# Two kernel-similarity layers through DRAM: attention split by batch between the value blocks, both kernel matrices staged side by side, and a new order of SP's stores, loads and waits

## What was changed

Attention on the pair before is issued by batch: k0, k1, then v0, v1, then k2, k3, then v2, v3, and VectorE and ScalarE take the matching places in their lists. The two kernel matrices of a pair are transposed into two halves of `turned`, and the second transpose no longer waits for the write of the first. SP issues the stores of the pair before around the second reading of the norms, then the block loads of a later pair; the first kernel matrix is written and read back ahead of the wait for the stores and the load of `s`.

```diff
@@ -766,10 +766,11 @@
 VALUES = ("v0", "v1", "v2", "v3")
 ATTEND = ("k0", "k1", "k2", "k3")
 BEGIN = VALUES + ("l0", "l2", "l1", "l3", "g0", "g2", "g1", "g3")
-FULL = ATTEND + BEGIN
-TURNOVER = ATTEND + VALUES + ("a0", "a1", "a2", "a3", "b0", "c0", "c1", "b1", "b2", "b3",
+BETWEEN = ("k0", "k1", "v0", "v1", "k2", "k3", "v2", "v3")
+FULL = BETWEEN + BEGIN[len(VALUES):]
+TURNOVER = BETWEEN + ("a0", "a1", "a2", "a3", "b0", "c0", "c1", "b1", "b2", "b3",
                               "l0", "l2", "d0", "d1", "l1", "l3", "o0", "o1", "o2", "o3", "g0", "g2", "g1", "g3")
-SHORT = ATTEND + VALUES
+SHORT = BETWEEN
 
 
 def halves(names):
@@ -989,7 +990,8 @@
                 for quarter in range(P // BLOCK):
                     of = slice(BLOCK * quarter, BLOCK * (quarter + 1))
                     sp.dma_start(turned_blocks(k_dram[b], quarter),
-                                 turned[of, 0:NC * C].rearrange("s (r x) -> s r x", r=P // BLOCK)).then_inc(k_out, 16)
+                                 turned[of, NC * C * b:NC * C * (b + 1)].rearrange(
+                                     "s (r x) -> s r x", r=P // BLOCK)).then_inc(k_out, 16)
                 sp.wait_ge(k_out, BLOCK_LOADS * (B * u + b + 1))
                 sp.dma_start(kT[:, b].rearrange("p q x t -> p (q x t)"), k_dram[b]).then_inc(kT_loaded[b], 16)
 
@@ -1008,17 +1010,19 @@
                 norms_back(u, 0)
                 half_back(u, 1)
                 norms_out(u, 1)
+                if previous is not None:
+                    store(u - 1, previous, 0)
+                norms_back(u, 1)
+                if previous is not None:
+                    store(u - 1, previous, 1)
                 if following is not None:
 
                     sp.wait_ge(xT_ready, ND * u + 2 * ND)
                     operands.load_blocks(sp, following)
-                norms_back(u, 1)
+                swap_kernel(u, 0)
                 if previous is not None:
-                    for b in range(B):
-                        store(u - 1, previous, b)
                     sp.wait_ge(y_stored, START + 16 * B * u)
                 sp.dma_start(s[:], pair_rows(pair)).then_inc(xres_loaded, 16)
-                swap_kernel(u, 0)
                 if "b3" in names:
                     sp.wait_ge(ring_free, order.filled("b3"))
                     operands.load_vo(sp, layer + 1)
@@ -1178,19 +1182,21 @@
                 if before:
                     kernel_high(u - 1, 1)
                 halves_out(1, 1)
+                highs("v0")
                 if before:
                     normalise(u - 1, 0)
-                highs("v0")
+                highs("v1")
                 exps(0)
+                highs("v2")
                 if before:
                     normalise(u - 1, 1)
-                highs("v1", "v2", "v3")
+                highs("v3")
                 if "a0" in names:
                     for name in ("a0", "a1", "a2", "a3", "b0", "b1", "b2", "b3"):
                         half_product_high(order, name)
-                highs("l0")
+                highs("l0", "l2")
                 exps(1)
-                highs("l2", "l1", "l3", "o0", "o1", "o2", "o3", "g0", "g2", "g1", "g3")
+                highs("l1", "l3", "o0", "o1", "o2", "o3", "g0", "g2", "g1", "g3")
                 kernel_high(u, 0)
                 if "a0" in names:
                     layer_scalars(layer + 1)
@@ -1353,11 +1359,9 @@
                 def kernel_transposed(b):
 
                     dve.wait_ge(k_ready, BC * u + NC * (b + 1))
-                    if b > 0:
-                        dve.wait_ge(k_out, BLOCK_LOADS * (B * u + b))
-                    else:
+                    if b == 0:
                         dve.wait_ge(half_out, BLOCK_LOADS * (B * u + B))
-                    at = turned[:, 0:NC * C].rearrange("p (r m c t) -> p c m r t", r=P // BLOCK, c=NC, m=NC, t=BLOCK)
+                    at = turned[:, NC * C * b:NC * C * (b + 1)].rearrange("p (r m c t) -> p c m r t", r=P // BLOCK, c=NC, m=NC, t=BLOCK)
                     for c in range(NC):
                         nc.vector.transpose(at[:, c], t_l[:, NC * b + c].rearrange(
                             "p (m r t) -> p m r t", m=NC, t=BLOCK)).then_inc(k_turned, 1)
@@ -1445,13 +1449,14 @@
                 if before:
                     residual(u - 1, 1, order)
                     row_moments(u - 1, 0)
-                    attended(u - 1, 1, order)
                 lows("v0")
                 whole_gram(0)
                 lows("v1")
+                if before:
+                    attended(u - 1, 1, order)
                 scaled_adjacency(0)
+                lows("v2")
                 cosines(0)
-                lows("v2")
                 gaussians(0)
                 normalisers(0)
                 lows("v3")
@@ -1600,11 +1605,11 @@
                 for i in range(NC, BC):
                     for k in LATEST:
                         half_gram(i, k)
-                if names is not BEGIN:
-                    for b in range(B):
+                for b in range(B):
+                    if names is not BEGIN:
                         attend(u - 1, b, order)
-                for i in range(BC):
-                    values(i)
+                    for i in range(NC * b, NC * (b + 1)):
+                        values(i)
                 if "a0" in names:
                     whole_products(order, layer + 1)
                 projections("l0", "l2")
```

## The program it belongs to

```python
def _layernorm(x, axis=-1, eps=1e-05):
    m = jnp.mean(x, axis=axis, keepdims=True)
    v = jnp.var(x, axis=axis, keepdims=True)
    return (x - m) / jnp.sqrt(v + eps)

def _L2_gnn_ref(h, causal_mask, W_lang, W_grav, W_V, W_O, gate_logit, log_sigma):
    z_l = jnp.einsum('bnd,ed->bne', h, W_lang)
    z_g = jnp.einsum('bnd,ed->bne', h, W_grav)
    v = jnp.einsum('bnd,ed->bne', h, W_V)
    zn = z_l / jnp.maximum(jnp.linalg.norm(z_l, axis=-1, keepdims=True), EPS)
    A_l = jnp.maximum(jnp.einsum('bnd,bmd->bnm', zn, zn), 0.0) * not_eye
    sq = jnp.sum(z_g * z_g, axis=-1, keepdims=True)
    d2 = jnp.maximum(sq + jnp.swapaxes(sq, -1, -2) - 2.0 * jnp.einsum('bnd,bmd->bnm', z_g, z_g), 0.0)
    sigma = jnp.exp(log_sigma)
    A_g = jnp.exp(-d2 / (2.0 * sigma * sigma)) * not_eye
    K_l = _row_stochastic_causal(A_l, causal_mask)   # A * mask / max(row sum, 1e-8); the mask is adj
    K_g = _row_stochastic_causal(A_g, causal_mask)
    w_l = jax.nn.sigmoid(gate_logit)
    K = w_l * K_l + (1.0 - w_l) * K_g
    out = jnp.einsum('bnm,bmd->bnd', K, v)
    return jnp.einsum('bnd,ed->bne', out, W_O)

x = _layernorm(x + _L0_gnn_ref(x, L0_gnn_wq, L0_gnn_wk, adj, L0_gnn_bm), axis=-1)
x = _layernorm(x + _L1_gnn_ref(x, adj, adj, L1_gnn_bias), axis=-1)
x = _layernorm(x + _L2_gnn_ref(x, adj, L2_gnn_W_lang, ...), axis=-1)
x = _layernorm(x + _L3_gnn_ref(x, adj, L3_gnn_W_lang, ...), axis=-1)
```

## Baseline

| | |
|---|---|
| time, median of 3 | 2028.36 us (2018.42 to 2030.8) |
| the profiled execution's own time | 2031.01 us |
| its span, mean granted clock | 2029.2 us, 0.973 |
| PE busy | 1848.5 us (91%) |
| DVE busy | 1529.5 us (75%) |
| ACT busy | 916.4 us (45%) |
| POOL busy | 712.7 us (35%) |
| share of the 16 DMA engines (queue q1) | 49.6% |
| HBM traffic | 168.63 MB read, 100.73 MB written |

### Its profile

One profiled execution on the slowest core, in us unless ns is written; L12 is line 12 of the kernel. 1 busy time (PEld: TensorE's weight loads), 2 busy tenths in 40 slices (PEclk: granted clock), 3 DMA queues, 4 the chain that ended last, 5 costly groups with the idle time before them and its releaser, 6 DMA issues.

```text
span 2029.2 us, 32123 instructions
## 1 busy us (share of the span) xinstructions
PE 1848.5 (91%) x9048; PEld 1526.7 (75%) x9048; DVE 1529.5 (75%) x4568; ACT 916.4 (45%) x1914; POOL 712.7 (35%) x685
## 2 busy tenths in 40 slices
PE   6999999999899999989998999998999999998895
PEld 6999999995677777777777777776777777776773
DVE  6888888885577777777777776587877777777676
ACT  4787787774233433433333343343433333333332
POOL 5788888882122232222222221222322222222221
PEclk9999999999999999999999999999999999999997
DMA  2332333362455565555556556356555555656534
GB/s 85 105 114 104 123 114 104 123 211 70 120 140 135 129 141 148 146 134 139 150 146 155 134 131 167 85 153 152 134 139 131 149 145 139 154 146 152 134 115 129
DMA packets 440761, 269.98 MB, mean 133 GB/s; under 512 B 288363, under 2 KB 362859, under 8 KB 440716
## 3 DMA queue, kind: packets, MB, share of 16 engines
q1 hardware_dynamic: 440716, 269.43, 49.6%
HBM read 168.63 MB, written 100.73 MB: 133 GB/s over the span
## 4 chain that ended last, share of the span: by engine, by line
SPq 22%; DMA 22%; PE 17%; DVE 8%; issue 5%; ACT 1%; DVEq 0%; ACTq 0%; POOL 0%; POOLq 0%
SPq L93 12%; DMA half_blocks<-l_turned 9%; PE wide L1577 8%; DMA out_x<-l_s 7%; DMA kernel_blocks<-l_turned 6%; DVE l_turned L1350 4%; SPq L971 4%; PE l_ring L1540 3%; PE l_ring L1544 3%; SPq L985 2%; SPq L991 2%; PE l_ring L1523 1%; DVE l_uT L1216 1%; PE l_ring L1498 1%; SPq L998 1%
## 5 line engine op out<-in xcount | busy, mean ns | idle before, releaser
L1062 POOL TENSOR_TENSOR l_kT<-l_kT 128x512 fp32r<-128x512 f32 x64 | 82.4, 1288 | 974.3 <-ACT l_kT L1135 974.3
L1498 PE MATMUL l_ring<-l_wvo,l_xT 128*128 128x512 f32 x1536 | 353.9, 389 | 1.0 <-DVE l_s L1289 1.0
L1498 PEld LDWEIGHTS l_ring<-l_wvo,l_xT 128*128 128x128 f32 x1536 | 288.1, 188 | 61.7 <-DVE l_s L1289 1.9
L1099 ACT ACTIVATE l_uT<-l_ring 128x512 fp32r<-128x512 f32 x256 | 145.0, 593 | 364.7 <-PE l_ring L1544 364.6
L1540 PE MATMUL l_ring<-l_xT,l_wg 128*128 128x512 f32 x640 | 188.0, 426 | 121.5 <-DVE l_uT L1216 121.3
L1540 PEld LDWEIGHTS l_ring<-l_xT,l_wg 128*128 128x128 f32 x640 | 118.3, 196 | 180.2 <-DVE l_uT L1216 159.1
L1577 PE MATMUL wide<-l_uT,l_xT 128*128 128x512 f32 x1024 | 249.5, 403 | 0.0
L1577 PEld LDWEIGHTS wide<-l_uT,l_xT 128*128 128x128 f32 x1024 | 203.0, 198 | 45.7
L1216 DVE TENSOR_TENSOR l_uT<-l_ring,l_uT 128x512 fp32r<-128x512 f32 x256 | 166.2, 676 | 75.4 <-ACT l_uT L1099 71.7
L1141 ACT ACTIVATE l_s<-l_s,l_nmr,l_rstd 128x512 f32<-128x512 f32 x128 | 96.9, 805 | 223.8 <-POOL l_nmr L1057 223.8
L1498 PE MATMUL l_ring<-l_v,l_kT 128*128 128x512 f32 x768 | 181.4, 392 | 17.6 <-issue 17.0
(11 more groups left out here) (146 smaller groups left out, 3298.3 us busy)
## 6 DMA issues: line engine op xcount, KB each, us to landing
l_x_tr<-out_x SPq DMA_DIRECT2D x128, 256.0 KB, 6.8
half_blocks<-l_turned SPq DMA_DIRECT2D x256, 128.0 KB, 2.7
l_halfT<-half_blocks SPq DMA_DIRECT2D x64, 512.0 KB, 4.7
l_s<-out_x SPq DMA_DIRECT2D x32, 1024.0 KB, 5.2
out_x<-l_s SPq DMA_DIRECT2D x64, 512.0 KB, 4.3
a_x_in<-in_x SPq DMA_DIRECT2D x32, 512.0 KB, 3.2
a_x_res<-in_x SPq DMA_DIRECT2D x32, 512.0 KB, 4.0
out_x<-a_yout SPq DMA_DIRECT2D x32, 512.0 KB, 2.8
```

Source lines behind the costliest of these rows:

```text
L1062: nc.gpsimd.tensor_tensor(lo, kT[:, b].rearrange("p q x t -> p x q t"), hi.bitcast(F32), ALU.subtract).then_inc(kT_ready, 1)
L1099: nc.scalar.activation(target(name, par)[HI], ring[:, order.bank(name)], ACT.Copy).then_inc(hi_ready, 1)
L1498: ins = nc.tensor.matmul(ring[:, bank], lhs(l, k), rhs(r, k), start=(n == 0), stop=(n == 3 * len(ks) - 1))
```

## Forecast, written ahead of the run

TensorE was taken to set the pace, with one open wait a turn. 3.6 us of waiting less about 1, plus 1 of clock, less 0.3: about 3.4 us over 32 turns, 110 us; 2028 to 1918 us, range 1882 to 1962.

## Timing with the edit

New time over old: 0.911, so faster.

The changed kernel took 1850.24 us (median of 4 runs, 1848.36 to 1851.95), the kernel before 2029.58 us beside it. The ratio is 0.911, with a 95% interval of 0.905 to 0.917. The forecast was 1918 us and 1882 to 1962; the gain was 179 us and not 110.

A forecast was written before the change was run, and what follows sets the result against it.

The forecast's parts named there:

- a stop of TensorE behind VectorE's last low parts: In the layers: TensorE sets the pace, with one open wait each turn for a bank VectorE's low parts free, 3.6 us.
- the stores and the first kernel write, moved ahead: In SP's list: counted only under what is given back, with block loads about 5 us later and tighter kernel swaps.
- the 2.95 us a turn that VectorE stood for the write: At the second transpose: with the tile's second half free, it no longer waits for the first write; 2.95 us gone.
- 1.0 us for the norm rows: In SP's list: norm rows issued ahead of the block loads end VectorE's wait for them; 1.0 us a turn gone.
- 0.3 us lost to tighter kernel swaps: At the kernel matrices' swaps: they get tighter, perhaps 0.3 us a turn given back.
- the new order of attention and values only spreads VectorE's residuals: In attention: the new order of attend and values adds no work, only spreads VectorE's residuals; no gain in the sum.
- 1 us of waiting at the last projection: At g3: about 1 us a turn remains, as combine and transposes still precede l3's low part.
- The block loads do start later in the turn: In SP's list: block loads start about 5 us later, as the second store waits for a normalise now after v2.
- read as 3.6 from a shorter one: TensorE's wait for VectorE's low parts: 31.8 us in 8.8 turns, taken as 3.6 us a turn.
- 2.1 us of slowed matmuls and small gaps, forecast as 1: Behind TensorE's wait: matmuls run slower, so the stall is also paid in clock, about 1 us more a turn.
- the forecast's 40.5: TensorE's undisturbed turn: 176 matmuls at 0.23 us each, 40.5 us, against 45.65 us between two turns' grams.
- The other side named: SP becomes the limit, its transposes starting about 1 us later: 2055 us; chance of slower by over 1% 0.03.

## Afterwards

### Why the prediction was right in kind and wrong in size and cause

**The main cause is SP's new order.** With it alone, the staging and the attention order left as they were, the kernel took 0.924 of the time before (1881.0 against 2032.6 us): 7.6 of the 8.9 points of the whole change. With the whole change but SP's order put back it took 0.955. Before, SP issued the block loads first, stood 8.7 us over them, then read the norm rows back, stored, stood 4.8 us until the stores had landed, and only then wrote the first kernel matrix. VectorE, in one turn, waited 1.1 us for the norm rows and 3.4 us for that write, and TensorE stopped behind it. In the new order the stores fly while SP waits for the norms and issues the loads. The reading back of the first kernel matrix, which can only follow its write, is issued 36.6 us after the start of the turn's half grams (SP's order alone) instead of 41.5 us, ahead of VectorE's second transpose, which no longer waits.

**That a stop of TensorE behind VectorE's last low parts bounds each turn was right.** TensorE waited 43.5 us in 500 us before, and 0.3 us after.

**The step that failed: the stores and the first kernel write, moved ahead, were put down as a cost.** The prediction gave the staging the 2.95 us a turn that VectorE stood for the write, gave SP's order 1.0 us for the norm rows, and gave the rest of SP's order nothing but 0.3 us lost to tighter kernel swaps. Its two gains can be run by themselves: with the staging, and only the norm rows read ahead of the block loads, the kernel took 1944.1 against 2030.4 us, 2.7 us a turn. With the stores and the first kernel write moved ahead as well it took 1883.8 us on the same chip, another 1.9 us a turn, which had stood in the forecast as a loss. The new attention order then brought it to 1850.2 us (beside 2029.6), 1.0 us a turn that the forecast put at nothing. These are the means over 32 turns, and add up to 5.6.

**That the staging removes the stop was wrong too.** With the staging alone the kernel took 0.957 of the time before, half of the gain. The wait for the write fell away, but the norm rows stayed tied to SP's block loads, and VectorE's wait for them grew from 0.9 to 2.6 us a turn. A wait's length in the profile was not its worth: a second one stood in series behind the same queue. And once SP's order is new, the staging is worth nothing by itself (0.928 with it, 0.924 without, intervals that overlap). Together with the attention order, which brings VectorE to the transpose earlier, it seems to pay: the whole change without the staging took 0.921 instead of 0.911 (on different chips, the intervals just touching), and TensorE waited 15.5 us in 500 instead of 0.3.

**That the new order of attention and values only spreads VectorE's residuals was wrong.** It takes away 2.9 us a turn in which VectorE stood for v1's high part, because ScalarE had its exponentials and a normalise ahead of it. By itself this gave nothing (1.000), as VectorE then stood longer for SP's norm rows (33.5 us in 500 instead of 10.1); with the other two parts it is the last 0.8 us of a turn, 40.7 to 39.9 us (0.928 to 0.911).

**That something would remain and something be given back was wrong.** The forecast left 1 us of waiting at the last projection and gave back 0.3 us; TensorE's waits in the change are 0.3 us in 500. The block loads do start later in the turn, 25.0 us after the grams instead of 19.0, as forecast, but not for the reason given: SP stands 4.7 us a turn for the norm rows to land and hardly for the normalise (2.1 us in 500). It did no harm: the loads took SP 6.6 us instead of 8.7.

**The size.** In the first layer a turn went from a mean of 46.2 us (646.4 us for 14 turns) to 40.1 us (561.5 us for 14), a gain of 6.1 us. The forecast's terms add up to 3.3 us, which it wrote as 3.4. The difference, about: a wait of 4.0 us a turn over a longer stretch, read as 3.6 from a shorter one (0.4); the 1 us expected to remain and the 0.3 us given back (1.3); and the rest, 6.1 less 4.0, which is 2.1 us of slowed matmuls and small gaps, forecast as 1 (1.1). Behind the stop that was read, the granted clock was 0.56 for 3.3 us, and behind the stops of the turns on either side of it about as low for 6.7 us (0.54) and 3.8 us (0.55); the clock's mean over 500 us went from 0.97 to 1.00. The sum should have been checked from the other end. The undisturbed turn is 176 matmuls at 0.227 us, 39.9 us (the forecast's 40.5 took a group's busy time, 11.04 us, where the next group starts after 10.88), and the forecast implied a turn of about 42 us while it named 1.3 us of what would keep it there.

**The other side named,** SP as the limit, did not occur in the change, but is near. With the staging and the norm rows alone moved ahead of the loads the time was 0.958. SP then still stood 3.3 us a turn for the stores ahead of the kernel write, and the reading back of the second kernel matrix came 5.6 us into the next turn.

### What to carry to other kernels

Where one engine issues all transfers in one list, read that list as a chain: each wait for a landing should have an independent transfer in flight and short issues ahead of long ones. Two waits of the same engine whose ends are both set by that list should not be added up and removed one by one; look for what ends the next one when the first is gone. When the bounding engine's undisturbed work per turn is known, forecast towards it, and put down by name every wait that is to keep the turn above it. What moves forward in such a list is a gain to be priced, not only what it pushes back.

### What the runs showed of the hardware that was not expected

The four block loads of the turns read hold SP's queue between 6.6 and 10.5 us for the same bytes: 8.67 us before (8.0 to 9.2 in the turns ahead of it), 10.48 us with the staging alone, 7.10 us with SP's order alone, 6.59 us in the change (6.0 to 7.7 in other turns). The long ones are issued about 1 us after the half blocks' read back, the short ones more than 5 us after it; that this is the reason was not tried. The DMA engines moved 163 GB/s at a share of 0.67 in the change without holding TensorE up, against 142 GB/s at 0.56 before.

A stop of TensorE of some 3 us can cost more than itself: in the turn read of the kernel before, the 8 matmuls behind it took 3.26 us instead of 1.8. It does not always: with the staging alone, a stop of 3.03 us was followed by 7.1 us at a granted clock of 1.00, with 27 matmuls in them.

The kernel before took 2029.6 us in one set of runs and 2076.7 us in another, on another chip, so that only runs beside each other can be compared at the level of a per cent.
